# A decoder layer on one core: the router's LayerNorm, transposes and logits of four of eight token tiles moved among self-attention's last output products

## The chip, the core and the metric

The kernel runs on one core of a Trainium2 chip. The metric is the device time of one execution in microseconds. Engines are named as in the profile: PE (TensorE, matmul), PEld (its weight loads), DVE (VectorE), ACT (ScalarE), POOL (GpSimd), SP (SyncE, which here only issues DMAs).

## The reference

The layer works on x of shape (32, 32, 512), that is 1024 tokens of 512 numbers, in three steps with a residual each:

```python
x = x + cross_attention(layernorm(x), ctx_512, ...)
x = x + self_attention(layernorm(x), wq, wk, wv, wo)     # 16 heads of 128, 4 key heads, causal
x = x + routed_moe(layernorm(x), gate_w, w0, w1, wo)

def _routed_moe(x, gate_w, w0, w1, wo):                  # E = 8 experts, K = 2, M = 1024
    logits = jnp.einsum('td,de->te', x, gate_w)
    top_logits, top_idx = jax.lax.top_k(logits, K)
    top_w = jax.nn.softmax(top_logits, axis=-1)
    cw = jnp.zeros((T, E), dtype=x.dtype).at[jnp.arange(T)[:, None], top_idx].add(top_w)
    out = jnp.zeros_like(x)
    for e in range(E):
        h = jax.nn.silu(x @ w0[e]) * (x @ w1[e])
        out = out + cw[:, e:e + 1] * (h @ wo[e])
```

The change touches the end of self-attention and the start of the third step.

## The kernel before, in words

Tokens lie in NT = 8 tiles of 128, `sh.x` in SBUF, one token to a partition. Large products are made of three passes each (lines 62 to 66): both operands are split in a high and a low part, the high part written by ScalarE as a rounding copy, the low part by VectorE or GpSimd as a subtraction (`split_lo`, line 57, and `write_lo`, line 1243). So each transposed or loaded operand costs a copy on ScalarE and a subtraction on VectorE or GpSimd.

**Self-attention** (`self_attention`, line 872) goes over four key heads j. The order of the work is a list of steps written by hand (lines 920 to 930); each engine walks through the same list and does what is its own. Products go to a ring of six PSUM banks (line 906), `job` numbers the steps that use it, and a step waits until the bank's user six jobs before has been emptied. For each j the output product of the eight tiles, `("out", j, t)`, is twelve matmuls of 512 columns, and VectorE adds the bank to `sh.x` (line 1066). For the last j it also takes the tile's statistics for the next LayerNorm (line 1069, which calls line 97). Tiles 4 to 7 stand at the end of the list with nothing between them. SP loads weights in this block and nothing else, GpSimd makes one copy per j.

The **LayerNorm** class (line 74) keeps statistics per tile. `variance` (line 99) aggregates them, `take_root` (line 106) is ScalarE's square root, `power` (line 111) is five small dependent steps on VectorE, `apply` (line 122) writes a normed tile.

A barrier of all engines ends each block (line 942 for self-attention's). **The expert block** (`moe`, line 1153) then does in this order:

1. LayerNorm of all eight tiles on VectorE into `xn`, which borrows the buffers of weight pieces 4 and 5 (line 1174). SP writes the normed tiles to DRAM (line 1259), between the loads of the first expert's six weight pieces, and x itself to `out` (line 1255).
2. TensorE transposes a tile (line 1623), ScalarE copies it (line 1386, two buffers), TensorE multiplies it with the gate for 8 logits per token (line 1555), tile by tile in turn, since `logits(t - 1)` follows the transposes of t. Between them ScalarE casts the first weight pieces (line 1387).
3. The routing, in two groups of tiles, `GROUPS = ((0, 6), (6, 8))` (line 1164). `choose` (line 1412) on VectorE: top two, gap, indices, one-hot. `rank` (line 1558) on TensorE counts earlier tokens of the same expert. `find_place` (line 1435) on VectorE computes each token's slot and builds matrices; `to_rows` (line 1565) on TensorE multiplies them, four matmul instructions to a tile, so that the ids and weights of every slot come out in order. VectorE runs choose(0), find_place(0), choose(1), find_place(1). Then the ids (line 1514) and the tables of how many tiles each expert has (lines 1519 to 1541).
4. GpSimd splits weight pieces 0, 1 and 2 as soon as ScalarE has cast them (line 1317), waits for the ids, gathers the rows of the first expert tile from DRAM (line 1322), then x of the same tokens from `out` (line 1324), then the rows of the second tile, and splits pieces 4 and 5 (line 1327). Each gather is a small copy of ids and an indirect DMA. VectorE splits piece 3 (line 1545).
5. Twenty expert tiles in loops (`over_tiles`, line 1226). In each, TensorE needs pieces 0 to 5 in turn (line 1603), the transposed rows of the next tile (line 1607), and GpSimd gathers and scatters.

`xT_ready` is raised when TensorE has transposed gathered rows (line 1576), `table_done` when the tables stand (line 1541), `lo_done[p]` when weight piece p is split.

## Time and profile before

| | |
|---|---|
| device time, three runs | 1110.66, 1112.89, 1116.3 us, median 1112.89 |
| the profiled execution's own time | 1114.81 us |
| its span, first to last instruction | 1113.0 us |
| PE busy | 1019.0 us, 92% of the span |
| DVE busy | 606.3 us, 54% |
| ACT busy | 387.7 us, 35% |
| POOL busy | 336.7 us, 30% |
| mean granted clock of PE, of full speed | 0.949 |

The stages of the span: cross-attention and its preparation up to about 402 us, self-attention up to 693.9 us, the expert block from there to the end. In an answer in order of time a line gives start and duration in us, engine, source line, operation, out<-in by tile names (s_ is self-attention's, f_ the expert block's, r_ln the router's LayerNorm), the shape, how many instructions the line merges, and in brackets the time that the engine sat idle before it with what released it. A line such as L59 or L1245 is that of a helper. PEclk is the granted clock as a share of full speed, 1.00 for 2.4 GHz and 0.50 for 1.2 GHz.

### The profile page before, as it was taken

To read this page: it belongs to the slowest core of one execution; us is meant where nothing else is said; L and a number is where in the kernel's file an instruction comes from. 1 tells how busy PE (TensorE), PEld (TensorE's weight loads), DVE (VectorE), ACT (ScalarE), POOL (GpSimd) and SP (SyncE) were. 2 spreads that over 40 slices of the span, in tenths; PEclk is the share of its full clock that TensorE was granted. 3 is DMA by queue.
4 is the path that set the end of the run, shared out by engine and by line. 5 is a ranking of instruction groups with operands and counts; after the bars stand their busy time and mean duration, and the time that the engine had idled before them with its cause. 6 is when DMAs were issued, how large, how long until landed. Compare 5 with 4: busy or idle time off the path is not lost. (4 is left out here: it accounts for less than half of the span.)

```text
span 1113.0 us, 15780 instructions
## 1 busy us (share of the span) xinstructions
PE 1019.0 (92%) x5766; PEld 851.9 (77%) x5767; DVE 606.3 (54%) x1024; ACT 387.7 (35%) x734; POOL 336.7 (30%) x256
## 2 busy tenths in 40 slices
PE   9799999995799969999999988749999999999997
PEld 8788888884468858878787876748888888788886
DVE  3747877885533244473736456461276545567271
ACT  3356757673222121120202111331245425345241
POOL 0248675852010000000000000343164552566262
PEclk9799999998799979999999999559999999999999
DMA  9413324433842031100011000943165653576300
GB/s 333 134 39 86 106 89 112 106 86 104 302 152 77 36 131 48 39 28 29 30 48 39 1 1 1 381 140 131 41 201 196 216 185 123 181 249 203 121 23 25
DMA packets 76148, 127.23 MB, mean 114 GB/s; under 512 B 12375, under 2 KB 25399, under 8 KB 75072
## 3 DMA queue, kind: packets, MB, share of 16 engines
q1 hardware_dynamic: 70176, 111.84, 30.7%
q0 software_dynamic: 4880, 12.59, 3.5%
q10 hardware_dynamic: 1040, 2.10, 0.6%
q8 instruction: 33, 0.54, 0.2%
q14 instruction: 19, 0.16, 0.0%
HBM read 112.03 MB, written 17.89 MB: 117 GB/s over the span
## 5 line engine op out<-in xcount | busy, mean ns | idle before, releaser
L64 PE MATMUL f_up<-f_w_hi,f_xT_lo 128*128 128x512 f32 x320 | 130.0, 406 | 1.4 <-DVE f_xT_lo L59 1.4
L66 PE MATMUL f_up<-f_w_hi,f_xT_hi 128*128 128x512 f32 x320 | 126.2, 394 | 0.0
L65 PE MATMUL f_up<-f_w_lo,f_xT_hi 128*128 128x512 f32 x320 | 125.7, 393 | 0.0
L1245 POOL TENSOR_TENSOR f_w_lo<-f_raw,f_w_hi 128x2048 fp32r<-128x2048 f32 x19 | 101.5, 5365 | 49.6 <-ACT f_w_hi L1340 49.6
L1340 ACT CAST f_w_hi<-f_raw 128x2048 fp32r<-128x2048 f32 x48 | 91.7, 1913 | 35.4 <-PE f_up L66 18.3
L1245 DVE TENSOR_TENSOR f_w_lo<-f_raw,f_w_hi 128x1024 fp32r<-128x1024 f32 (+1 forms) x57 | 99.8, 1781 | 3.1 <-issue 1.9
L970 POOL COPY s_v<-s_v_all 128x1024 f32<-128x1024 f32 x4 | 4.2, 1044 | 320.0 <-PE s_ring L66 320.0
L610 ACT ACTIVATE x_attn<-x_score,x_negmax 128x257 f32<-128x257 f32 x128 | 59.0, 474 | 50.1 <-DVE x_negmax L638 50.0
L59 DVE TENSOR_TENSOR f_hT_lo<-f_hT,f_hT_hi 128x512 fp32r<-128x512 f32 x40 | 27.6, 691 | 81.2 <-ACT f_hT_hi L1354 81.2
L66 PEld LDWEIGHTS f_up<-f_w_hi,f_xT_hi 128*128 128x128 f32 x320 | 60.8, 190 | 13.6
L64 PEld LDWEIGHTS f_up<-f_w_hi,f_xT_lo 128*128 128x128 f32 x320 | 60.8, 190 | 13.2 <-DVE f_xT_lo L59 1.8
L65 PEld LDWEIGHTS f_up<-f_w_lo,f_xT_hi 128*128 128x128 f32 x320 | 61.0, 191 | 11.8
L1354 ACT CAST f_hT_hi<-f_hT 128x512 fp32r<-128x512 f32 x40 | 23.5, 587 | 133.0 <-PE f_hT L1588 133.0
L64 PE MATMUL f_y_bank<-f_w_hi,f_hT_lo 128*128 128x512 f32 x160 | 62.3, 390 | 1.5 <-DVE f_hT_lo L59 1.5
L66 PE MATMUL f_y_bank<-f_w_hi,f_hT_hi 128*128 128x512 f32 x160 | 62.3, 390 | 0.0
L65 PE MATMUL f_y_bank<-f_w_lo,f_hT_hi 128*128 128x512 f32 x160 | 62.2, 389 | 0.0
L579 POOL TENSOR_TENSOR x_attn<-x_attn,x_recip 128x1024 f32<-128x1024 f32 x32 | 60.6, 1893 | 0.0
L64 PE MATMUL s_ring<-s_woT_hi,s_o_lo 128*128 128x512 f32 x128 | 51.9, 405 | 2.3 <-DVE s_o_lo L59 2.3
L64 PE MATMUL s_ring<-s_xT_hi,s_wqT_lo 128*128 128x512 f32 x128 | 51.9, 405 | 0.0
L64 PE MATMUL o_acc<-o_wm_hi,o_c_lo 128*128 128x512 f32 x128 | 49.9, 390 | 1.7 <-DVE o_wm_lo L59 1.7
L1501 DVE SCALAR_TENSOR_TENSOR ctx_tile<-f_y_bank,f_weight,ctx_tile 128x512 f32<-128x512 f32 x20 | 14.9, 746 | 66.7 <-DMA ctx_tile<-out,f_id_now 36.5
L988 ACT CAST s_woT_hi<-s_ring 128x512 fp32r<-128x512 f32 x16 | 9.4, 587 | 117.9 <-PE s_ring L1108 117.9
(285 smaller groups left out, 2601.8 us busy)
## 6 DMA issues: line engine op xcount, KB each, us to landing
f_raw<-in_w SPq DMA_DIRECT2D x32, 1024.0 KB, 5.1
f_raw<-in_ffn_wo SPq DMA_DIRECT2D x16, 1024.0 KB, 7.4
x_end_all<-last_key_weights SPq DMA_DIRECT2D x32, 256.0 KB, 3.4
o_raw<-ctx_out SPq DMA_DIRECT2D x8, 1024.0 KB, 4.8
ctx_out<-ctx_tile SPq DMA_DIRECT2D x22, 256.0 KB, 3.6
p_wq<-in_Wq SPq DMA_DIRECT2D x4, 1024.0 KB, 10.2
x_raw<-in_ctx SPq DMA_DIRECT2D x32, 128.0 KB, 2.9
o_wo<-in_Wo SPq DMA_DIRECT2D x4, 1024.0 KB, 9.9
```

The source lines that it names most:

```text
L59: return nc.vector.tensor_tensor(out, value, hi.bitcast(F32), ALU.subtract)
L64: nc.tensor.matmul(out, lhs_lo, rhs_hi, start=first, stop=False)
L65: nc.tensor.matmul(out, lhs_hi, rhs_lo, start=False, stop=False)
L66: return nc.tensor.matmul(out, lhs_hi, rhs_hi, start=False, stop=last)
L579: nc.gpsimd.tensor_tensor(attn[:, at, :, 0:LC * P], attn[:, at, :, 0:LC * P], recip[:, at].unsqueeze(2).to_broadcast([P, 4, LC * P]), ALU. ...
L610: nc.scalar.activation(attn[:, n % THREE, g], score[g][:, 0:L], ACT.Exp, bias=negmax[:, n % THREE, g:g + 1], accum_out=total[:, n % THREE, ...
L970: nc.gpsimd.tensor_copy(v[:, :, :], v_all[:, :, j * P:(j + 1) * P]).then_inc(v_done, 1)
L988: nc.scalar.copy(woT_hi[:, s[2]], bank[:, :]).then_inc(hi_done, 1)
L1245: return engine.tensor_tensor(w_lo[:, p, at], raw[:, p, at], w_hi[:, p, at].bitcast(F32), ALU.subtract)
L1340: nc.scalar.copy(w_hi[:, p], raw[:, p]).then_inc(hi_done[p], 1)
L1354: nc.scalar.copy(hT_hi[:, u], hT_bank[u][:, :].rearrange("p (q t) -> p q t", q=QH)).then_inc(hT_hi_done, 1)
L1501: v.scalar_tensor_tensor(base, y_bank[:, :], weight[:, bass.ds(c, 1)], base, ALU.mult, ALU.add).then_inc(y_added, 1)
```

## The change

Self-attention's step list ends otherwise for the last key head: variance and root of tiles 0 to 3 (`var`), output product 4, `pow` (the five small steps and the four normed tiles, into `rows_n`, which lies in `ctx_tile`), product 5, transposes of tiles 0 and 1 (`rows`, in the ring, copied by ScalarE), product 6, logits of 0 and 1, transposes of 2 and 3, product 7, logits of 2 and 3. The logits go to `sh.logit_bank`, a PSUM bank that was self-attention's second score bank and is the expert block's first bank for transposed h. SP stores each tile of x as soon as its last product is added, and the four normed tiles. A bank of the ring that a `rows` step used is freed by ScalarE's semaphore.

In the expert block the LayerNorm, transposes and logits are of tiles 4 to 7, all transposes ahead of all logits. The groups are of four tiles each; VectorE runs choose(0), choose(1), find_place(0), find_place(1), TensorE both ranks ahead of `to_rows(0)`. GpSimd splits piece 0 before the ids, piece 1 after the first two gathers and the tables, and gathers the second tile's rows behind that; VectorE splits pieces 2 and 3. Piece 4 no longer waits for the transposes. The second expert's loads wait for the first transposed rows.

```diff
@@ self_attention, steps
-            steps += [("out", j, 3)] + more[DCH + 3:] + [("out", j, t) for t in range(NT // 2, NT)]
+            steps += [("out", j, 3)] + more[DCH + 3:]
+            if j + 1 < KVH:
+                steps += [("out", j, t) for t in range(NT // 2, NT)]
+        steps += [("var", 0, AHEAD), ("out", j, 4), ("pow", 0, AHEAD), ("out", j, 5), ("rows", 0), ("rows", 1), ("out", j, 6)]
+        steps += [("logit", 0), ("logit", 1), ("rows", 2), ("rows", 3), ("out", j, 7), ("logit", 2), ("logit", 3)]
@@ self_attention, sync
+                for t in range(5):
+                    store_x(t)
+                for t in range(4):
+                    store_rows(t)
+                store_x(5)
+                store_x(6)
...
+                store_x(7)
@@ self_attention, scalar
+                    if s[0] == "var":
+                        route_ln.take_root(act, *s[1:])
+                    elif s[0] == "rows":
+                        t = s[1]
+                        act.wait_ge(ready, job[s] + 1)
+                        nc.scalar.copy(rows_T[:, t], ring[job[s] % NB][:, :].rearrange("p (c t) -> p c t", c=DCH)).then_inc(rows_copied, 1)
@@ self_attention, vector
+                    if s[0] == "var":
+                        route_ln.variance(dve, *s[1:])
+                    elif s[0] == "pow":
+                        route_ln.power(dve, *s[1:])
+                        for t in range(*s[1:]):
...
+                            route_ln.apply(t, rows_n[:, t % NR], sh.x[:, t]).then_inc(row_done, 1)
@@ self_attention, tensor
+                    if s[0] == "rows":
+                        pe.wait_ge(row_done, s[1] + 1)
+                        for c in range(DCH):
+                            mm = nc.tensor.transpose(bank[:, c * P:(c + 1) * P], rows_n[:, s[1] % NR, c * P:(c + 1) * P], sh.ident[:, :])
+                    elif s[0] == "logit":
+                        t = s[1]
+                        pe.wait_ge(sh.const_in, 48)
+                        pe.wait_ge(rows_copied, t + 1)
+                        for c in range(DCH):
+                            mm = nc.tensor.matmul(sh.logit_bank[:, t * E:(t + 1) * E], rows_T[:, t, c], sh.gate[:, c],
+                                                  start=c == 0, stop=c == DCH - 1)
+                        mm.then_inc(sh.logits_ready, 1)
@@ moe
-    GROUPS = ((0, 6), (6, NT))
+    GROUPS = ((0, AHEAD), (AHEAD, NT))
@@ moe, sync
-                load(0, 0)
-                sp.dma_start(out_d.rearrange("(n p) d -> p n d", p=P), sh.x[:, :, :]).then_inc(x_out, 16)
-                load(0, 1)
-                for t in range(NT):
-                    sp.wait_ge(xn_done, t + 1)
-                    sp.dma_start(sh.xn_dram[t * P:(t + 1) * P], xn[:, t]).then_inc(xn_out, 16)
-                load(0, 2)
+                for p in range(3):
+                    load(0, p)
+                for t in range(AHEAD, NT):
+                    sp.wait_ge(xn_done, t - AHEAD + 1)
+                    sp.dma_start(sh.xn_dram[t * P:(t + 1) * P], xn[:, t - AHEAD]).then_inc(xn_out, 16)
                 load(0, 3)
-                sp.wait_ge(turned, NT)
-                sp.wait_ge(xn_out, 16 * NT)
                 load(0, 4)
+                sp.wait_ge(turned, NT - AHEAD)
+                sp.wait_ge(xn_out, 16 * (NT - AHEAD))
                 load(0, 5)
+                sp.wait_ge(xT_ready, 1)
                 for e in range(1, E):
@@ moe, gpsimd
-                for p in range(3):
-                    lo(0, p)
+                lo(0, 0)
                 pool.wait_ge(ids_done, 1)
...
                 gather_base(0, slice(0, 1))
+                pool.wait_ge(table_done, 1)
+                lo(0, 1)
                 pool.wait_ge(xT_ready, 1)
                 gather_rows(1, slice(1, 2))
@@ moe, scalar
-                    if t in (4, 6):
-                        hi(0, t // 2 - 2)
...
+                hi(0, 0)
+                for a, (t0, t1) in enumerate(GROUPS):
+                    act.wait_ge(gap_done, a + 1)
+                    nc.scalar.activation(ratio[:, t0:t1], gap[:, t0:t1], ACT.Exp).then_inc(ratio_done, 1)
+                    if a == 0:
+                        hi(0, 1)
@@ moe, vector
-                for a in range(len(GROUPS)):
-                    choose(a)
-                    find_place(a)
+                choose(0)
+                choose(1)
+                find_place(0)
+                find_place(1)
...
-                dve.wait_ge(hi_done[3], 1)
-                write_lo(v, 3, 0, 2).then_inc(lo_done[3], 1)
+                for p in (2, 3):
+                    dve.wait_ge(hi_done[p], 1)
+                    write_lo(v, p, 0, 2).then_inc(lo_done[p], 1)
@@ moe, tensor
-                for t in range(NT):
-                    pe.wait_ge(xn_done, t + 1)
...
+                for t in range(AHEAD, NT):
+                    pe.wait_ge(xn_done, t - AHEAD + 1)
...
                     mm.then_inc(turned, 1)
-                    if t >= 1:
-                        logits(t - 1)
-                logits(NT - 1)
+                for t in range(AHEAD, NT):
+                    logits(t)
                 pe.wait_ge(ones_done, 1)
                 rank(0)
+                rank(1)
                 to_rows(0)
-                rank(1)
```

## Rows read from the trace of the kernel before

**Rows 1.** Stages: busy us (instructions) of PE, PEld, DVE, ACT, POOL; PEclk, DMA share, GB/s

```profile
690.00:694.00 4.00, 2.12 (x10) 1.42 (x8) 2.21 (x4) 0.07 (x1) 0.08 (x1) 1.00 0.00 0
694.00:697.20 3.20, 0.00 (x0) 0.02 (x1) 2.56 (x16) 1.42 (x2) 1.05 (x3) 0.75 0.56 142
697.20:717.40 20.20, 20.07 (x96) 19.75 (x96) 7.14 (x29) 9.77 (x12) 7.82 (x2) 0.50 1.05 386
...
747.60:753.60 6.00, 6.00 (x14) 4.74 (x15) 2.12 (x1) 4.58 (x4) 5.62 (x2) 0.50 0.64 188
```

**Rows 2.** PE in order of time: start, us, instruction, idle time before it and releaser

```profile
697.21 1.94 PE L1623 MATMUL f_up<-ident,f_raw 128*128 128x128 f32 x8 [5.09 <-DVE f_raw L123]
...
713.85 3.42 PE L1555 MATMUL f_hT<-gate,f_xnT 128*128 128x8 f32 x16
```

**Rows 3.** DVE at the end of self-attention and the start of the expert block, same view

```profile
692.88 0.69 DVE L97 BATCH_NORM_STATS2 r_ln_stats<-x_res 128x6 f32<-128x512 f32 x1
694.05 0.64 DVE L102 BATCH_NORM_AGGREGATE r_ln_mv<-r_ln_stats 128x2 f32<-128x6 f32 x8 [0.48 <-PEq L942]
```

**Rows 4.** ACT, table load of the root and first weight cast, same view

```profile
693.93 1.28 ACT L109 ACT_TABLE_LOAD   x1 [14.09 <-PEq L942]
...
707.22 1.90 ACT L1340 CAST f_w_hi<-f_raw 128x2048 fp32r<-128x2048 f32 x1
```

**Rows 5.** DVE in the routing, first group of six tiles, same view

```profile
713.23 0.21 DVE L1416 COPY f_logit<-f_hT 128x48 f32<-128x48 f32 x1 [12.96 <-PE f_hT L1555]
...
714.01 0.17 DVE L1420 TENSOR_TENSOR f_gap<-f_top 128x6 f32<-128x6 f32 x1
...
715.04 3.60 DVE L1424 CAST f_chosen<-f_top_at 128x12 f32<-128x12 uint32 x1
...
720.30 0.16 DVE L1446 TENSOR_SCALAR f_den<-f_ratio 128x6 f32<-128x6 f32 x1
...
721.68 0.21 DVE L1451 TENSOR_TENSOR f_place<-f_xT_bank,numbers 128x48 f32<-128x48 f32 x1 [0.79 <-PE f_xT_bank L1563]
```

**Rows 6.** DVE in the routing, second group of two tiles, and the ids

```profile
727.53 0.17 DVE L1416 COPY f_logit<-f_hT 128x16 f32<-128x16 f32 x1
...
729.40 0.16 DVE L1446 TENSOR_SCALAR f_den<-f_ratio 128x2 f32<-128x2 f32 x1
...
733.65 0.17 DVE L1451 TENSOR_TENSOR f_place<-f_up,numbers 128x16 f32<-128x16 f32 x1 [3.70 <-PE f_up L1563]
733.86 0.97 DVE L1453 TENSOR_TENSOR f_pick<-f_one_hot,f_place 128x32 f32<-128x32 f32 x1
...
739.68 0.22 DVE L1514 TENSOR_SCALAR f_unfilled<-f_y_bank 128x64 f32<-128x64 f32 x1 [2.16 <-PE f_y_bank L1569]
```

**Rows 7.** PE in the routing, same view

```profile
727.66 5.49 PE L1569 MATMUL f_y_bank<-x_res 128*128 128x128 f32 x24 [6.08 <-DVE x_res L1461]
...
733.19 0.37 PE L1563 MATMUL f_up<-f_earlier,f_ones 128*128 128x16 f32 x2
...
737.57 2.07 PE L1569 MATMUL f_y_bank<-x_res 128*128 128x128 f32 x8 [3.79 <-DVE x_res L1461]
745.06 1.11 PE L1575 MATMUL f_xT_bank<-ident,ctx_tile 128*128 128x128 f32 x4 [5.42 <-DMA ctx_tile<-normed_rows,f_id_next]
```

**Rows 8.** POOL, splits beside the routing, same view

```profile
714.11 4.50 POOL L1245 TENSOR_TENSOR f_w_lo<-f_raw,f_w_hi 128x2048 fp32r<-128x2048 f32 x1 [0.38 <-ACT f_w_hi L1340]
730.26 4.53 POOL L1245 TENSOR_TENSOR f_w_lo<-f_raw,f_w_hi 128x2048 fp32r<-128x2048 f32 x1 [11.65 <-ACT f_w_hi L1340]
```

**Rows 9.** PE in the first expert tile, same view

```profile
758.70 0.60 PE L1575 MATMUL f_xT_bank<-ident,ctx_tile 128*128 128x128 f32 x4
...
768.25 0.39 PE L64 MATMUL f_y_bank<-f_w_hi,f_hT_lo 128*128 128x512 f32 x1
```

**Rows 10.** Line 1245: engine, instructions, ns minimum/median/maximum, first and last start

```profile
L1245 DVE TENSOR_TENSOR f_w_lo<-f_raw,f_w_hi x57: 1210/1217/5651, 747.4 to 1072.2; 128x1024 fp32r<-128x1024 f32 x56, 128x2048 fp32r<-128x2048 f32 x1
L1245 POOL TENSOR_TENSOR f_w_lo<-f_raw,f_w_hi x19: 4503/5585/5608, 709.2 to 1076.7; 128x2048 fp32r<-128x2048 f32 x19
```

More of the change, by code:

```diff
@@ L49 @@
 MASKED = -3.0e38
+AHEAD = 4
 NUMBERS = 2 * E + P + E * T // P + 2 * NT + MAXTILE + 8 + T // P
@@ L903, in self_attention @@
         wvT_lo = o_lo[:, 0:2, :].rearrange("p g t -> p (g t)").rearrange("p (c n) -> p c n", c=DCH)
-        ln = sh.self_norm
+        ln, route_ln = sh.self_norm, sh.route_norm
+        rows_n = sh.ctx_tile[:, :, :].rearrange("p h t -> p (h t)").rearrange("p (n d) -> p n d", d=D)
+        NR = 4
+        rows_T = qT[:, :, :, :].rearrange("p b g s -> p (b g s)")[:, 0:AHEAD * D].rearrange("p (n c t) -> p n c t", n=AHEAD, c=DCH)
         NB = 6
         ring = [ctx.enter_context(nc.psum_tensor(f"s_ring{n}", [P, BANK], F32)) for n in range(NB)]
-        score = [ctx.enter_context(nc.psum_tensor(f"s_score{n}", [P, BANK], F32)) for n in range(HALVES)]
+        score = [ctx.enter_context(nc.psum_tensor("s_score0", [P, BANK], F32)), sh.logit_bank]
         wq_in, wk_in, wo_in, wv_in, mask_in = (sem(n) for n in ("wq_in", "wk_in", "wo_in", "wv_in", "mask_in"))
@@ L962, in _, with store_x, store_rows @@
                     sp.dma_start(wo[:, :, :], wo_d[j]).then_inc(wo_in, 16)
+                out_d = A["out"].rearrange("b s d -> (b s) d")
+                def store_x(t):
+                    sp.wait_ge(free, by_dve["out", KVH - 1, t] + 1)
+                    sp.dma_start(out_d[t * P:(t + 1) * P], sh.x[:, t]).then_inc(sh.x_out, 16)
+                def store_rows(t):
+                    sp.wait_ge(row_done, t + 1)
+                    sp.dma_start(sh.xn_dram[t * P:(t + 1) * P], rows_n[:, t % NR]).then_inc(sh.rows_out, 16)
+                for t in range(5):
[4 more added lines that the diff above has]
+                store_x(6)
+                for t in range(4, AHEAD):
+                    store_rows(t)
+                store_x(7)
             @block.gpsimd
@@ L966, in _ @@
                 for j in range(KVH):
-                    pool.wait_ge(free, job["v", NT - 1] + 1)
+                    pool.wait_ge(free, by_dve["v", NT - 1] + 1)
                     pool.wait_ge(ready, job["kT", j, 0] + 1)
@@ L1067, in _ @@
                         if j == KVH - 1:
-                            dve.wait_ge(free, job[s] + 1)
-                            sh.route_norm.statistics(sh.x[:, t], t)
+                            dve.wait_ge(free, by_dve[s] + 1)
+                            route_ln.statistics(sh.x[:, t], t)
             @block.tensor
@@ L1078, in _ @@
                               "v": lambda: ("xT", NT - 1), "kT": lambda: ("wkT", s[1], DCH - 1), "qT": lambda: ("wqT", s[1], DCH - 1)}.get(s[0])
-                    settled = [] if source is None else [job[source()]]
-                    emptied = [] if n is None or n < NB else [n - NB]
+                    settled = [] if source is None else [by_dve[source()]]
+                    emptied = [] if n is None or n < NB or jobs[n - NB] in by_act else [by_dve[jobs[n - NB]]]
                     if settled or emptied:
                         pe.wait_ge(free, max(settled + emptied) + 1)
-                    if s[0] == "xT":
+                    if n is not None and n >= NB and jobs[n - NB] in by_act:
+                        pe.wait_ge(rows_copied, by_act[jobs[n - NB]] + 1)
+                    if s[0] == "rows":
[10 more added lines that the diff above has]
+                        mm.then_inc(sh.logits_ready, 1)
+                    elif s[0] == "xT":
                         pe.wait_ge(xn_done, s[1] + 1)
@@ L1203, in moe @@
         up = [ctx.enter_context(nc.psum_tensor(f"f_up{n}", [P, BANK], F32)) for n in range(UP)]
-        hT_bank = [ctx.enter_context(nc.psum_tensor(f"f_hT{n}", [P, BANK], F32)) for n in range(2)]
+        hT_bank = [sh.logit_bank, ctx.enter_context(nc.psum_tensor("f_hT1", [P, BANK], F32))]
         y_bank, xT_bank = (ctx.enter_context(nc.psum_tensor(f"f_{n}_bank", [P, BANK], F32)) for n in ("y", "xT"))
@@ L1503, in _ @@
                 dve.sem_inc(y_added, 1)
-                ln.variance(dve, 0, NT)
-                ln.power(dve, 0, NT)
-                for t in range(NT):
-                    ln.apply(t, xn[:, t], sh.x[:, t]).then_inc(xn_done, 1)
+                ln.variance(dve, AHEAD, NT)
+                ln.power(dve, AHEAD, NT)
+                for t in range(AHEAD, NT):
+                    ln.apply(t, xn[:, t - AHEAD], sh.x[:, t]).then_inc(xn_done, 1)
                 dve.wait_ge(const_in, 48)
                 then(v.memset(earlier[:, 0], 0.0))
-                for a in range(len(GROUPS)):
-                    choose(a)
-                    find_place(a)
+                choose(0)
+                choose(1)
+                find_place(0)
+                find_place(1)
                 dve.wait_ge(ids_ready, 1)
@@ L1668, in decoder_layer @@
         project_context(nc, A, sh)
+        sh.logit_bank = ctx.enter_context(nc.psum_tensor("logit_bank", [P, BANK], F32))
+        sh.x_out, sh.rows_out, sh.logits_ready = (ctx.enter_context(nc.semaphore(n)) for n in ("x_out", "rows_out", "logits_ready"))
         self_attention(nc, A, sh)
```

42 lines of the change are left out of this document (22 added, 20 removed).

## The prediction

> **What bounds the kernel now.** The chain of waits was read first: until 692 us and again from 748 us it is nearly all TensorE, and between them it passes through LayerNorm, logits, routing tables and a gather. The stages of that stretch come next [rows 1]: what a reader is to see there is that TensorE works under its full clock of 2.4 GHz at the end of self-attention, that the granted clock falls to half within the idle 5.09 us behind the last output product, and that the 20 us of transposes and logits are then run at 1.2 GHz with PE busy all the time. The third view is each engine in order of time. TensorE's last output product ends at 692.12 (697.21 less the idle 5.09), [rows 2]; VectorE's last statistics end at 693.57 and the expert block starts at 693.93 [rows 3, 4]. First transposes 697.21, VectorE's first routing step 713.23, the ids 739.68 [rows 2, 5, 6]. From the block's start to the ids it is 45.75 us, and every link is a dependency, so what leaves this stretch leaves the span. From the ids on (gather, first product, expert tiles) TensorE is again the bound.
>
> **The change, part by part.** I follow one time, the start of the ids step, A being the start of the expert block.
>
> *Self-attention grows.* TensorE gets sixteen transposes and the logits of four tiles. At half clock eight transposes lie 0.22 us apart each (1.94 us with the tail of the last) and a logit matmul costs 3.42/16 = 0.213 us [rows 2]. At full clock I take half of each: 16 x 0.11 = 1.76 us, 32 x 0.107 = 3.4 us. The bounds for the logits are 3.4 and, if they don't follow the clock, 6.8 us; two small matmuls at a higher granted clock took 0.37 us with their tail [rows 7], which is nearer the half. The first transposes wait for VectorE. Between output products 4 and 5 of this last head group VectorE adds and takes statistics (1.45 us, the time from 692.12 to 693.57), then scales: from the root's end at 695.4 (693.93 + 1.28 + 0.21, the last an estimate from the load's end and the next step) to the first transposes at 697.21 is 1.75 us. That is 3.3 us against some 2.7 us of a product of twelve matmuls (ten ran in the last 2.12 us [rows 1]), so a wait of about 0.6 us (bounds 0 and 1.5). The sum is 5.8 us: TensorE ends at 697.9. VectorE's last add and statistics now lie beside the last two tiles' logits (1.7 us against 1.45), so of its 1.45 us tail nothing is left. A moves from 693.93 to 697.9 + 0.36 = 698.3, that is +4.4 us. ScalarE's root table load of 1.28 us [rows 4] moves to where ScalarE is idle, four copies likewise. SP gets eight stores of x and four of rows, in a queue that has nothing else behind the wait, while DMA moves nothing [rows 1]; only the last store of x stands close to the block's end, beside the last logits. I cost them at nothing; were SP's last issue uncovered it would be some 0.5 us. VectorE's four row writes are in front of the add of product 5, whose bank is wanted only by product 7.
>
> *LayerNorm of four.* From A to the first transposes it was 3.28 us [rows 2, 4]. Four aggregates fewer are 0.32 us [rows 3], and the load is gone if the table stays: 2.96 (3.28 if it doesn't).
>
> *Transposes and logits of four.* No longer interleaved, all at half clock: 16 x 0.22 + 32 x 0.213 = 3.5 + 6.8 us. The logits end at A + 13.3 instead of A + 19.3 for the first group of six (713.23) and A + 23.4 for all. VectorE chooses for the first four beside them, at no cost.
>
> *Choosing and placing.* For six tiles the choice took 7.07 us, 713.23 to 720.30, of which the cast stood 3.60 us instead of under 0.2 [rows 5]. For two it took 1.87 us [rows 6]. Without that stall six are 3.64, and four, half way, 2.76. Placing took 727.66 - 720.30 - 0.79 = 6.57 us for six and 737.57 - 729.40 - 3.70 - 0.80 = 3.67 us for two [rows 5 to 7], so 5.1 for four; the 0.80 is what the pick stood too long. The matrices of sixteen rows take 3.8 us, between 5.49 for 24 and 2.07 for eight [rows 7]; the first sixteen run beside the second placing, the second sixteen don't.
>
> *The stall.* Both long instructions ended with a split on GpSimd: the cast at 718.64, the split at 718.61; the pick at 734.83, the split at 734.79 [rows 5, 6, 8]. The new order keeps one such meeting. ScalarE copies the last tile's transposes after the second tile's logits, A + 9.9 to 10.4, casts the first weights in 1.90 us [rows 4], and GpSimd splits them from A + 12.4 to 16.95. VectorE's second choice starts at A + 13.4, its subtraction of the gap, of two operands in SBUF as the pick is, at A + 14.15. By the row of the pick it stands until 16.95: 2.8 us. Then 2.0 us are left of the choice: A + 19.0. The bounds are no stall (A + 16.2) and this one; were the cast alone held, A + 18.2.
>
> By the Trainium skill, SBUF — State Buffer, section "SBUF: two separate sides", a VectorE instruction with two SBUF inputs and a GpSimd one that reads SBUF exclude each other for their whole length, whoever starts first. That speaks against the part of the change that is to free VectorE: it would leave a stall of 2.8 us, and the gain would be 8.2 us and not 9.0 (cast alone held) or 11.0 (none).
>
> *The end of the routing.* Two placings, A + 19.0 + 10.2 = 29.2, then 3.8 us of TensorE: the ids at A + 33.0 = 731.4, against 739.68. **The gain is 8.2 us**: 12.7 less in the expert block, 4.4 more in self-attention, with rounding.
>
> *Behind the ids.* GpSimd's second split starts after the tables and the second gather issue, 5.4 us behind the ids, and takes 4.5, to 9.9. VectorE splits pieces 2 and 3 (each 2.3 us, an estimate from two halves of 1.21 [rows 10]) at 9.9 and 12.4, GpSimd's second row gather starts between them at 12.2. The first gather's rows were transposed 5.4 us after the ids step and 4.9 after it could start [rows 6, 7]; the second's come by 17.1 and are wanted at 758.70 - 739.68 = 19.0 [rows 9]. GpSimd's splits of pieces 4 and 5 end at 19.2 and 23.8; the second is wanted at 768.25 - 739.68 = 28.6 [rows 9]. So none of it costs, with 1.9 and 4.8 us to spare. The loads of expert 1 now wait for the first transposed rows; they are wanted over a tile later. The first product starts at half clock as before: 14 matmuls in 6 us [rows 1].
>
> The sum is against the profiled execution's 1114.8 us: 1106.6. The median of the runs is 1112.9, 1.9 lower; on it the forecast is **1104.7 us**.
>
> **The rivals.**
> *More is gained*: TensorE's clock is back at 2.4 GHz in the second four's transposes and logits, since it now idles 3.4 us and not 5.1 before them: their 10.3 us become 5.2. The stalled split moves ahead with them, so the ids come some 4.5 us sooner: 1100.2. Or VectorE isn't held: 2.8 us, 1101.9. For it: the clock was still at full in part of the stretch in which it fell, 0.75 on average over 3.2 us [rows 1]. Against: TensorE's last work before the idle time is logits, and the clock was at half through 20 us that were half logits [rows 1].
> *Little is left*: the logits cost as much in self-attention as here (+3.4), or the clock falls there and output product 7 too runs at half (+2.7). One gives 1108.1, both 1110.8. For it: logits keep PE busy, yet the clock doesn't rise under them [rows 1]. Against: they come two tiles at a time, between dense products.
> *Slower*: GpSimd becomes the bound of the first tile. Everything it did before the ids bar one split it now does behind them, beside VectorE's splits. Line 1245 on VectorE takes 1.21 us free and 5.65 held [rows 10]. If id copy, gather issue and both splits of 4 and 5 were each held 4.4 us, piece 5 comes 17.8 late, 13.0 after its slack: 4.8 us slower than before, 1117.7. It decides from 13.0 us of lateness on. Against: GpSimd's own longest is 5.61 where 4.50 is free, 1.1 us each [rows 10].
> *The change doesn't do what it says*: the root's table is loaded again and the split that meets VectorE stays; the one is 0.3 us, the other in the forecast.
>
> **How the numbers follow.** Forecast 0.62 (gain 6 to 10.5 us), more gained 0.14, little left 0.20, slower 0.04. A measurement of this kernel can tell 0.5%, 5.6 us, from no change. The first two cases are faster by more, and a little of the third: 0.77. Most of the third and a part of the fourth lie within: 0.20. Slower by more: 0.03. The range reaches from the more-gained case, 1099.5, to the little-left one's, 1110.5; about one in seven is left out.
>
> **What would show it.** The chain should have the expert block start near 698.3 and the ids step near 731.4. Line by line: transposes of the rows in self-attention about 0.11 us each and logits 0.11; the last output product at full clock; the second four's transposes at half clock; the gap's or the cast's instruction ending with a GpSimd split; two matrix stretches of sixteen of 3.8 us, the first hidden; the first product 7.9 us behind the ids step, with no wait for a split in the first tile. The forecast is wrong if self-attention grows by more than 6 us, if the clock is up in the logits of the expert block, or if TensorE waits in the first tile for GpSimd.

## The result, and the profile after

| | before | after |
|---|---|---|
| device time, eleven runs each, median | 1115.18 us (1110.66 to 1117.03) | 1106.41 us (1103.81 to 1110.25) |
| ratio, with its 95% interval | | 0.9928 (0.991 to 0.9946) |
| span of the profiled execution | 1113.0 us | 1104.7 us |
| mean granted clock of PE | 0.949 | 0.960 |
| start to the expert block (A) | 693.93 | 697.96 |
| A to the ids step | 45.75 | 31.31 |
| ids step to the end | 373.32 | 375.43 |

The change makes the kernel faster by 0.7% (0.5 to 0.9), 8 us. The forecast was 1104.7 us and a gain of 8.2 us; the profiled execution took 1106.4 us against the 1106.6 forecast for it. (The 1104.7 was counted down from 1112.89 us, the median of the first three runs of the kernel before; of eleven it is 1115.18.) The last three rows, which add up to the spans, are how the two traces are compared: +4.03, -14.44, +2.11, in sum -8.30. The gain forecast was +4.4, -12.7 and 0. The first is as forecast, and the other two are off by 1.7 and 2.1 us in opposite directions; most of the experiments went to them. One of the six executions of a kernel below (e9) took 2013.66 us, nearly twice the others' time, and stands in no median or ratio here.

After, PE in order of time (columns as in [rows 2]):

```profile
690.34 1.84 PE L1140 MATMUL logit_bank<-gate,s_qT 128*128 128x8 f32 x16
692.04 1.07 PE L1134 MATMUL s_ring<-ident,ctx_tile 128*128 128x128 f32 x8
...
695.71 1.84 PE L1140 MATMUL logit_bank<-gate,s_qT 128*128 128x8 f32 x16
701.08 3.65 PE L1684 MATMUL f_up<-ident,f_raw 128*128 128x128 f32 x16 [3.53 <-DVE f_raw L124]
704.52 6.84 PE L1618 MATMUL f_hT<-gate,f_xnT 128*128 128x8 f32 x32
...
722.15 3.79 PE L1632 MATMUL f_y_bank<-x_res 128*128 128x128 f32 x16 [3.96 <-DVE x_res L1522]
...
727.18 2.05 PE L1632 MATMUL f_y_bank<-x_res 128*128 128x128 f32 x16 [1.02 <-DVE x_res L1522]
734.61 1.12 PE L1638 MATMUL f_xT_bank<-ident,ctx_tile 128*128 128x128 f32 x4 [5.37 <-DMA ctx_tile<-normed_rows,f_id_next]
...
749.75 0.66 PE L1638 MATMUL f_xT_bank<-ident,ctx_tile 128*128 128x128 f32 x4 [2.74 <-DMA ctx_tile<-normed_rows,f_id_next]
```

The same kind of matmul stands at two speeds. The sixteen logit matmuls inside self-attention take 1.84 us, the 32 of the expert block 6.84, nearly twice as much for one. The matrices of sixteen take 3.79 us and then 2.05. The granted clock says why, in the stages after (columns as in [rows 1]):

```profile
690.00:694.00 4.00, 4.00 (x32) 3.75 (x31) 1.39 (x2) 1.07 (x2) 0.00 (x0) 1.00 0.40 149
...
698.00:701.00 3.00, 0.00 (x0) 0.00 (x0) 2.43 (x12) 0.20 (x1) 1.09 (x3) 0.71 0.70 178
699.00:700.00 1.00, 0.00 (x0) 0.00 (x0) 0.62 (x5) 0.20 (x1) 0.09 (x1) 0.63 0.92 94
701.00:711.20 10.20, 10.12 (x48) 10.15 (x49) 3.86 (x25) 4.90 (x6) 0.70 (x1) 0.50 1.04 387
720.00:726.00 6.00, 3.85 (x18) 3.85 (x18) 5.66 (x15) 0.00 (x0) 0.00 (x0) 0.50 0.00 0
726.00:730.00 4.00, 2.22 (x17) 1.93 (x17) 1.79 (x7) 0.00 (x0) 0.18 (x1) 0.93 0.00 0
```

Full speed (2.4 GHz) among the output products, down to half within the 3.53 us in which TensorE waits for LayerNorm (the line 699.00:700.00 is the one microsecond of the line above it in which it falls), half through the transposes and logits, and full again just behind the first matrices.

VectorE at the stall and up to the ids, and behind it GpSimd from its split there to the second row gather, after:

```profile
711.40 0.19 DVE L1477 COPY f_logit<-f_hT 128x32 f32<-128x32 f32 x1 [6.19 <-PE f_hT L1618]
...
712.03 3.00 DVE L1481 TENSOR_TENSOR f_gap<-f_top 128x4 f32<-128x4 f32 x1
...
717.00 0.16 DVE L1507 TENSOR_SCALAR f_den<-f_ratio 128x4 f32<-128x4 f32 x1
...
722.02 0.16 DVE L1507 TENSOR_SCALAR f_den<-f_ratio 128x4 f32<-128x4 f32 x1
...
729.27 0.22 DVE L1576 TENSOR_SCALAR f_unfilled<-f_y_bank 128x64 f32<-128x64 f32 x1 [2.14 <-PE f_y_bank L1632]
```

```profile
710.50 4.50 POOL L1305 TENSOR_TENSOR f_w_lo<-f_raw,f_w_hi 128x2048 fp32r<-128x2048 f32 x1 [11.41 <-DMA normed_rows<-f_raw]
...
734.67 4.56 POOL L1305 TENSOR_TENSOR f_w_lo<-f_raw,f_w_hi 128x2048 fp32r<-128x2048 f32 x1
739.17 2.27 POOL L1349 COPY f_id_next<-f_ids 128x1 int32<-128x1 int32 x1
742.29 2.22 POOL L1345 DMA_INDIRECT ctx_tile<-normed_rows,f_id_next  x1 [0.85 <-POOL f_id_next L1349]
```

A subtraction of four numbers per partition, 0.17 us when free, stands for 3.00 and ends at 715.03, with the split that ends at 715.00. The last two lines belong to the second row gather. Its id copy, one element per partition and 0.18 us before the change (746.24), takes 2.27 and ends at 741.44, a hold that was in the forecast. The last line wasn't: the issue of the gather takes 2.22 where the one before the change took 1.02 (747.28).

The chain of waits, after, from the ids on (start, length, what):

```profile
733.62 1.02 POOL ctx_tile L1345
734.67 4.56 POOL f_w_lo L1305
739.23 2.21 POOL f_id_next L1349
741.58 0.58 issue
742.29 7.42 DMA ctx_tile<-normed_rows,f_id_next
749.75 0.66 PE f_xT_bank L1638 x4
```

The chain no longer runs through TensorE's first tile: it goes over GpSimd to the second gather, whose rows take 7.42 us from issue to landing, where the first gather's took 3.6.

### The profile page after: what moved, and what is told of

It reads as the page before. It is cut to its first block and busy times, and to the rows that moved or that the text cites. A ratio compares the mean times of both kernels' runs of the same rounds, so it can differ in the third digit from the quotient of the medians.

```text
span 1104.7 us, 15796 instructions
## 1 busy us (share of the span) xinstructions
PE 1011.1 (92%) x5766; PEld 845.2 (77%) x5767; DVE 609.7 (55%) x1031; ACT 388.0 (35%) x735; POOL 334.6 (30%) x255
## 5 line engine op out<-in xcount | busy, mean ns | idle before, releaser
L1305 POOL TENSOR_TENSOR f_w_lo<-f_raw,f_w_hi 128x2048 fp32r<-128x2048 f32 x18 | 96.0, 5355 | 34.1 <-ACT f_w_hi L1401 22.6
L1305 DVE TENSOR_TENSOR f_w_lo<-f_raw,f_w_hi 128x1024 fp32r<-128x1024 f32 (+1 forms) x58 | 104.1, 1826 | 3.1 <-issue 1.9
L67 PEld LDWEIGHTS f_up<-f_w_hi,f_xT_hi 128*128 128x128 f32 x320 | 60.6, 189 | 13.3
L66 PE MATMUL o_acc<-o_wm_lo,o_c_hi 128*128 128x512 f32 x128 | 50.5, 395 | 0.0
L67 PE MATMUL o_acc<-o_wm_hi,o_c_hi 128*128 128x512 f32 x128 | 50.4, 394 | 0.0
```

Source lines behind the costliest of these rows:

```text
L66: nc.tensor.matmul(out, lhs_hi, rhs_lo, start=False, stop=False)
L67: return nc.tensor.matmul(out, lhs_hi, rhs_hi, start=False, stop=last)
L1305: return engine.tensor_tensor(w_lo[:, p, at], raw[:, p, at], w_hi[:, p, at].bitcast(F32), ALU.subtract)
```

## The experiments

Ratios are to the kernel before on the same chip, with 95% intervals. The first row is that of the result. Three chips served for the others; the kernel before took 1113.05 us on the first (e1 to e4), 1116.72 on the second (e5 to e8) and 1111.58 on the third (e9 to e11). The last columns are of one profiled execution each. Self-attention's part is the same program in all but e5, and yet A lies between 696.95 and 703.25, so whole spans can't be compared to a few us. The columns behind A vary less, but not by nothing: e8 and e9 are one program, and differ by 1.8 us from A to the ids and by 2.1 behind them. Smaller differences in a column are believed here only where single lines show them.

| kernel | median us | ratio | A | A to ids | ids to end |
|---|---|---|---|---|---|
| after | 1106.41 | 0.9928 (0.991, 0.9946) | 697.96 | 31.31 | 375.43 |
| e1_cast_early | 1104.47 | 0.9912 (0.9882, 0.9942) | 698.74 | 28.51 | 375.85 |
| e2_gather_first | 1108.02 | 0.9955 (0.9931, 0.9979) | 698.18 | 31.32 | 374.60 |
| e3_loads_later | 1103.66 | 0.9918 (0.9894, 0.9943) | 697.03 | 31.31 | 370.36 |
| e4_splits_before | 1112.11 | 0.9995 (0.9972, 1.0018) | 698.58 | 39.29 | 371.93 |
| e5_splits_alone | 1115.28 | 0.9987 (0.9967, 1.0008) | 700.99 | 41.67 | 374.54 |
| e6_cast_and_loads | 1104.83 | 0.9904 (0.9868, 0.994) | 701.12 | 28.50 | 371.68 |
| e7_keep_busy | 1106.91 | 0.9920 (0.989, 0.9949) | 696.95 | 28.75 | 373.70 |
| e8_place_early | 1102.28 | 0.9867 (0.9822, 0.9911) | 703.25 | 23.23 | 374.62 |
| e9_place_early_again | 1098.97 | 0.9886 (0.9861, 0.9911) | 700.83 | 25.00 | 372.57 |
| e10_busy_start | 1099.32 | 0.9889 (0.987, 0.9909) | 699.04 | 25.35 | 372.71 |
| e11_busy_before_product | 1099.72 | 0.9888 (0.9862, 0.9913) | 701.27 | 25.01 | 372.72 |

### What holds the gap's subtraction

ScalarE casts the first weights two tiles earlier, so that GpSimd's split is over before VectorE's second choice:

```diff
@@ moe, scalar, behind the copy of tile t's transposes
+                    if t == AHEAD + 1:
+                        hi(0, 0)
...
-                hi(0, 0)
```

> The changed kernel with one line of ScalarE moved: the cast of weight piece 0 stands between the copies of the second four's second and third transposed tiles instead of behind the fourth, so GpSimd splits piece 0 while VectorE waits for logits. Theory (the gap's subtraction stood 3.00 us because GpSimd's split 710.50 to 715.00 held what both need in SBUF): the gap takes about 0.17 us, the ids step comes 2.8 us after-block-start sooner (28.5 instead of 31.3 us after the block's start), and the whole gains some 2.8 us. Rival (the subtraction waited for something else, the exponential table or a DMA): the gap still takes about 3 us and the ids step stays at 31.3.

The split ran at 706.31 for 4.51 us, and then, in VectorE's order of time in this kernel:

```profile
712.82 0.17 DVE L1482 TENSOR_TENSOR f_gap<-f_top 128x4 f32<-128x4 f32 x1
```

0.17 instead of 3.00, and the ids 2.80 us sooner. So the cause of the stall is the split's place in time, and its price in the routing is what the forecast gave it. The expectation had some 2.8 us for the whole as well; by medians no gain over the changed kernel can be told from its interval: behind the ids nothing had been mended, TensorE still sat idle for 1.99 us before the second rows.

### What delays the second row gather

Two edits of one place each. e2 gives GpSimd the gather before the split of piece 1:

```diff
@@ moe, gpsimd
-                pool.wait_ge(table_done, 1)
-                lo(0, 1)
                 pool.wait_ge(xT_ready, 1)
                 gather_rows(1, slice(1, 2))
+                pool.wait_ge(table_done, 1)
+                lo(0, 1)
```

> The changed kernel with GpSimd's second row gather ahead of its split of piece 1. Theory (the gather came late because it stood behind the split and VectorE's splits then held GpSimd): its issue takes 1.0 instead of 2.2 us, TensorE's idle 2.74 us before the second transposed rows goes, but the split of piece 1 ends 14.5 us behind the ids step where TensorE wants it at 12.9, so that TensorE waits about 1.6 us for it instead; net 1 to 3 us less behind the ids. Rival (the gather is slow by itself or by TensorE's clock): the idle time stays where it was.

e3 leaves GpSimd alone and lets SP start the loads of the second expert only when the second gather's rows are in:

```diff
@@ moe, sync
-                sp.wait_ge(xT_ready, 1)
+                sp.wait_ge(rows_in, 32)
                 for e in range(1, E):
```

> The changed kernel with expert 1's loads held until the second row gather has landed. Two theories of why that gather took 7.4 us from issue to landing instead of 3.3: A, GpSimd was held while it wrote the descriptors, 1.2 us, and the rest is the DMA queues being full of expert 1's loads: then issue stays 2.2 us and the landing comes after 4.5 us, the idle 2.74 us before the second transposed rows goes to nothing, and the time behind the ids falls by 2 to 4 us. B, all of it is GpSimd being held: then landing stays near 7.4 us and the idle time stays.

In e2 the gather was issued in 1.03 us and landed 4.8 us later than its issue, and no wait stood before the second rows. In their place TensorE waited for the weights, since the split now came behind the gather and beside VectorE's two. PE in e2:

```profile
744.03 0.80 PE L65 MATMUL f_up<-f_w_hi,f_xT_lo 128*128 128x512 f32 x1 [2.18 <-POOL f_w_lo L1305]
```

A wait had been exchanged for another of nearly its size; of the 5 us that e3 found e2 has 0.8, less than the 1 to 3 expected, and its ratio, 0.9955, is no better than the changed kernel's. In e3 GpSimd's two lines are those of the changed kernel, 2.26 and 2.22 us, so the hold is still there; yet the rows landed 4.4 us from issue, not 7.4. The stages of that stretch, first the changed kernel, then e3:

```profile
737.00:744.00 7.00, 6.87 (x24) 5.58 (x25) 6.59 (x3) 4.83 (x4) 6.14 (x3) 0.77 0.91 316
744.00:750.00 6.00, 3.26 (x16) 2.41 (x15) 0.69 (x1) 0.00 (x0) 5.97 (x3) 1.00 0.98 367
```

```profile
737.00:744.00 7.00, 7.00 (x28) 5.64 (x27) 6.21 (x3) 3.95 (x4) 6.11 (x4) 0.83 0.00 0
744.00:750.00 6.00, 6.00 (x32) 5.05 (x31) 1.02 (x3) 1.28 (x3) 6.00 (x2) 1.00 0.63 207
```

With the second expert's loads the DMA engines are busy 91 to 98% of the time (316 to 367 GB/s) while the gather is under way; without them they were idle up to its landing. The gather's 7.4 us are thus about 3.2 for itself (4.4 less the hold), 1.2 in which GpSimd is held by VectorE, and 3.0 that come of the loads. Two other profiles say how much that last part varies. In e4, below, the issue isn't held (1.02 us) and the rows still take 7.9 us; in e2 the loads run too, and they take 4.8. Whether the rows wait in line behind loads or share the DMA engines with them isn't shown. TensorE had no wait before the second rows in e3, they were transposed 17.63 us behind the ids step instead of 20.48, and the stretch to the end is 5.1 us shorter. Of these 5.1, 2.85 is the rows' time and about 1.4 the clock: behind its 2.74 us of idle time in the changed kernel TensorE ran seven matmuls 0.43 us apart, and in e3 0.23. By the third tile's rows the difference is 4.5 us (39.85 behind the ids step against 35.37); the rest comes later and isn't placed. The ratio's interval overlaps with the changed kernel's, so the gain is shown by stage, not by the median.

### What each part of the change is worth

e4 undoes the splits alone (GpSimd splits pieces 0 to 2 ahead of the ids, VectorE piece 3), e5 makes them alone on the kernel before, together with the wait of the second expert's loads for the first transposed rows:

```diff
@@ moe, gpsimd (e4; e5 is this edit the other way round in the kernel before)
-                lo(0, 0)
+                for p in range(3):
+                    lo(0, p)
                 pool.wait_ge(ids_done, 1)
...
-                pool.wait_ge(table_done, 1)
-                lo(0, 1)
```

> The changed kernel with the part on GpSimd's splits undone: pieces 0, 1 and 2 are split by GpSimd ahead of the ids, VectorE splits piece 3 alone, the second gather has nothing before it. Theory: two more splits of 4.5 us lie beside VectorE's choice and placing, each of them holds a VectorE instruction of two SBUF operands for nearly its length, so the ids step comes 7 to 9 us later (38 to 40 us after the block's start), while the first tile's idle 2.74 us goes; in sum 5 to 7 us slower than the changed kernel. Rival (the splits hold VectorE once only, as before): the ids step comes 1 to 4 us later, and the sum is within 2 us of the changed kernel.

> The kernel before with the split part of the change alone: GpSimd splits piece 0 ahead of the ids, piece 1 after the tables, VectorE pieces 2 and 3, and expert 1's loads wait for the first transposed rows. Theory: the cast of 3.60 us and the pick of 0.97 us fall to their free 0.2 us, so the ids step comes 4.2 us sooner, some 41.5 us behind the block's start instead of 45.76; behind the ids the second gather lands late and costs 2 to 3 us. Sum: 1 to 2.5 us faster than the kernel before, within what can be told from no change. Rival (the two parts need each other: the split of piece 0 meets another instruction of the first choice here): the ids step moves by less than 2 us and the sum is slower by some 2 us.

VectorE in e4, with one GpSimd line behind it:

```profile
712.65 3.00 DVE L1480 TENSOR_TENSOR f_gap<-f_top 128x4 f32<-128x4 f32 x1
...
716.24 3.89 DVE L1484 CAST f_chosen<-f_top_at 128x8 f32<-128x8 uint32 x1
720.16 4.47 DVE L1486 TENSOR_TENSOR f_one_hot<-numbers,f_chosen 128x64 f32<-128x64 f32 x1
```

```profile
711.12 13.43 POOL L1305 TENSOR_TENSOR f_w_lo<-f_raw,f_w_hi 128x2048 fp32r<-128x2048 f32 x3 [11.41 <-ACT f_w_hi L1400]
```

Three splits, three held instructions, one for each; the free durations are 0.17, 0.17 and 0.23. The ids come 7.98 us later, and of these 3.5 come back behind them. LayerNorm, transposes and logits moved without the splits thus gain nothing that can be told (0.9995), nor do the splits moved without them (0.9987): in e5 the ids come 4.1 us sooner, 1.2 are lost behind them to the same late gather (2.49 us of idle time, landing 7.3), and A is 7 us late in that profile, although self-attention is there the program of before. Nothing that can be told isn't nothing: each interval holds a gain of 3 us, and by the stages each has about that (e4: 4.65 us lost at A, 6.46 gained from there to the ids and 1.39 behind them; e5: 4.08 gained before the ids and 1.22 lost behind them). What the two do to each other is plain between A and the ids: the splits' part is worth 7.98 us there with the logits early, and 4.08 with the logits as before. The reason is in the two orders: before the change one of GpSimd's splits met the first choice and one a pick [rows 5, 6, 8], while with the logits early and the splits left where they were all three fall on the one choice.

### Both mended

> The changed kernel with both repairs: the cast of piece 0 early (gap not held) and expert 1's loads behind the landing of the second row gather. Theory: they add up, ids step 28.5 us behind the block's start, no wait for the second transposed rows, span about 1104.7 - 2.8 - 4 = 1097 to 1099 us and a median 5 to 8 us below the changed kernel's. Rival (what the earlier ids give is taken back in the first tile): the time from the ids step to the end stays at 373 us or more and the median is within 3 us of the changed kernel's.

The gap's 0.17 us, the ids at 28.50 us and no wait before the second rows came together, as expected. The time didn't: a median 5 to 8 us below the changed kernel's was expected, and the ratios, 0.9904 and 0.9928, are 2.7 us apart with intervals that overlap. The stretch behind the ids is 1.3 us longer than in e3. That is the clock: in e6 fourteen matmuls of the first product run at half speed, in e3 seven, which at 0.20 us each is 1.4, and the second rows are transposed at 18.99 and not 17.63 us.

### Whether the clock can be kept up

e7 has 26 transposes of the identity at the block's start that nothing reads, while TensorE would wait for LayerNorm:

```diff
@@ moe, tensor
                 pe.wait_ge(const_in, 48)
+                for n in range(26):
+                    nc.tensor.transpose(up[3][:, 0:P], sh.ident[:, :], sh.ident[:, :])
```

> The changed kernel with 26 more transposes of the identity into an unused bank at the start of the expert block on TensorE, about 2.8 us at full clock, where TensorE waits 3.1 us for the LayerNorm; nothing reads them. Theory (the granted clock fell because TensorE was idle): it stays at 2.4 GHz and the second four's transposes and logits take some 5.2 us instead of 10.1, the ids step comes 4 us sooner or more where the held gap moves with the split. Rival (it falls for the logits, which are sparse work): transposes take 1.8 us, then the clock falls within the logits and the gain is under 3 us; if it falls before them anyway, nothing is gained.

PE in e7:

```profile
696.99 4.59 PE L1682 MATMUL f_up<-ident 128*128 128x128 f32 x26 [0.44 <-PEq L953]
701.38 2.06 PE L1686 MATMUL f_up<-ident,f_raw 128*128 128x128 f32 x16
703.27 2.97 PE L1618 MATMUL f_hT<-gate,f_xnT 128*128 128x8 f32 x26
```

One microsecond out of them (stage), and VectorE's cast in the second choice:

```profile
698.00:699.00 1.00, 1.00 (x8) 1.00 (x7) 0.63 (x5) 0.20 (x1) 0.09 (x1) 0.63 0.90 86
```

```profile
708.34 3.87 DVE L1485 CAST f_chosen<-f_top_at 128x8 f32<-128x8 uint32 x1
```

The 26 take 4.59 us and not the 2.8 of full clock, so the clock fell although TensorE had been idle for 0.44 us only. It fell where it falls without them: the microsecond that begins 1.05 us behind A has a mean of 0.63 here, and the one that begins 1.04 behind A has 0.63 in the changed kernel, where TensorE stands idle. So the fall doesn't need the wait for LayerNorm, against the theory; what brings it on isn't shown. What the filler changed is the rise: the clock was back when the 26 ended, sixteen transposes then took 2.06 us and the logits 0.11 us each (26 of the 32 stand in the line). The filler delays the block's transposes by 1.3 us and saves 4.7. But the saving met the stall: the choice came sooner, and GpSimd's split held its cast for 3.87 us. 2.6 us were left before the ids, where 4 were expected, and nothing in the median.

### A version that beats both

e8 takes all of GpSimd's splits out of the routing, lets VectorE place the first four tiles while TensorE does the logits of the second four, gives GpSimd the second gather before any split and keeps e3's edit:

```diff
@@ moe, vector
                 choose(0)
-                choose(1)
                 find_place(0)
+                choose(1)
                 find_place(1)
...
+                dve.wait_ge(hi_done[0], 1)
+                write_lo(v, 0, 0, 2).then_inc(lo_done[0], 1)
                 xT(0)
-                for p in (2, 3):
+                for p in (1, 3):
@@ moe, gpsimd
-                lo(0, 0)
                 pool.wait_ge(ids_done, 1)
...
-                pool.wait_ge(table_done, 1)
-                lo(0, 1)
                 pool.wait_ge(xT_ready, 1)
                 gather_rows(1, slice(1, 2))
+                lo(0, 2)
@@ moe, tensor
                     logits(t)
+                    if t == AHEAD:
+                        rank(0)
```

(The ratio of the first group is taken on ScalarE between the copies of the block's second and third tile.)

> The changed kernel with the first four's placing done while the second four's logits run: rank(0) behind the first of their logits, the exponential of the first group behind ScalarE's second copy, VectorE in the order choose, place, choose, place. No split on GpSimd ahead of the ids: VectorE splits piece 0 behind the tables, pieces 1 and 3 behind the transposed rows, GpSimd gathers the second rows first and then splits 2, 4 and 5; expert 1's loads behind the second gather. Theory: logits end 14.3 us behind the block's start, second choice ends at 17, second placing at 22, ids step at 25.9 instead of 31.3, nothing waits in the first tile for longer than 1 us: span 1094 to 1097 us. Rival (with less work between, the weights of the first tile come late): TensorE waits 2 us or more in the first tile for pieces 2 or 4, and the span is above 1098.

> The kernel of e8_place_early once more, so that two further edits stand against it on one chip. Theory: its gain of 1.3% (interval 0.8 to 1.8) is real; ratio 0.985 to 0.989, 23.2 us from the block's start to the ids. Rival: it was chance of few runs, and its ratio is that of e6_cast_and_loads, 0.990 or above.

With both sets of runs it stands at 0.987 and 0.989 of the kernel before: 1.1 to 1.3% faster, against 0.7 for the change. In both profiles neither gap nor cast is held (0.17 us). The spans of the profiles, 1101.1 and 1098.4 us, miss the 1094 to 1097 that were expected of e8: A stood at 703.25 and 700.83, and behind the ids the two took 4.3 and 2.2 us longer than e3. The two profiles of this one program differ by 1.8 us from A to the ids, and PE's order of time shows why. In e8's run, then in e9's:

```profile
709.46 0.96 PE L1622 MATMUL f_hT<-gate,f_xnT 128*128 128x8 f32 x8
```

```profile
707.40 1.71 PE L1622 MATMUL f_hT<-gate,f_xnT 128*128 128x8 f32 x8
```

The clock rose sooner in the one than in the other, with the same work and the same 3.53 us of waiting ahead of it. Behind the ids the second gather's issue still takes 2.9 us beside VectorE's splits, and TensorE waits 0.54 and 0.29 us for GpSimd's split.

Two fillers on top, again transposes that nothing reads: e10 has sixteen at the block's start, e11 forty behind the last matrices.

> e8_place_early with sixteen transposes of the identity at the block's start, which nothing reads. Theory: as in e7_keep_busy the clock is back at 2.4 GHz before the block's own transposes, and these and the logits take half as long; with the rank of the first four tiles and their places moved ahead too, the ids come 2 to 3.5 us sooner than the 23.2 us of e8_place_early. Rival: sixteen are too few (1.8 us of work in 3.1 us), TensorE idles behind them and the transposes and logits run at half clock as before: no change, 23.2 us.

> e8_place_early with forty transposes of the identity, which nothing reads, behind the last matrices of the routing, where TensorE idles 5.4 us until the first gathered rows are there. Theory: the clock stays at 2.4 GHz (40 x 0.11 = 4.4 us of work), and the first product, of which seven matmuls took 0.64 us instead of 0.39 in the changed kernel, starts at full clock: 1.5 to 2 us less from the ids to the end, nothing before. Rival: the clock falls in the 1.4 us between the transposed rows and the first product all the same: nothing gained. A second rival: the first product's later parts then meet splits that aren't ready, and TensorE waits for GpSimd's or VectorE's by what it had gained.

Neither gains: 0.9889 and 0.9888 beside 0.9886. In e10 eight logits took 0.96 us, and the second gap stood 13.54 us behind A instead of 14.93; then the second matrices ran at half clock and gave it back, so that the ids came at 25.35, where 2 to 3.5 us less than 23.2 was expected. PE in e10, then in e9:

```profile
720.58 3.77 PE L1636 MATMUL f_y_bank<-x_res 128*128 128x128 f32 x16 [0.86 <-DVE x_res L1524]
```

```profile
723.74 2.05 PE L1636 MATMUL f_y_bank<-x_res 128*128 128x128 f32 x16 [0.89 <-DVE x_res L1524]
```

In e11 the first rows were transposed at full clock (0.66 us for four, 1.11 in e9), and then the clock fell in the 1.80 us for which TensorE waits for ScalarE and VectorE; the first product's matmuls took 0.63 us as before, as the first rival said.

## Why the prediction was right, and where it wasn't

*Self-attention* grew by 4.03 us where 4.4 was forecast. The wait before the first rows was 0.33 us, not 0.6, the transposes and logits ran at full clock (1.07 us for eight with their tail, 1.84 for sixteen). TensorE's end moved from 692.12 to 697.55, which is 5.4 where the sum said 5.8; the fourth output product had started 0.40 us sooner (680.55 against 680.95), before anything of the change. One pair of profiles would be thin for this, as A alone varies by 6 us, but the distance from product 4's start to A doesn't: 12.97 and 12.98 us in the two profiles without this part of the change (before, e5), 17.36 to 17.42 in the eleven with it. The step is 4.4 us in all of them. The root's table load stands in self-attention (679.47), and none at the block's start.

*LayerNorm, transposes, logits of four*: the first transposes at A + 3.12 (2.96 forecast), the last logit at A + 13.4 (13.3). The clock was at half as forecast, and the first rival with it fell.

*The stall* was forecast by the line: the gap's subtraction, 2.8 us, choice over at A + 19.0. It stood 3.00 and the choice ended at A + 19.04. e1 shows the cause. The trace agrees with the rule of the Trainium skill, SBUF — State Buffer, section "SBUF: two separate sides", that the prediction drew on: the subtraction stands from its start to the end of the split, 3 us for what takes 0.17 free.

*The end of the routing*: two placings took 5.0 and 5.1 us, as forecast. **The first step that failed is the matrices of sixteen rows, 3.8 us each.** The first took 3.79, the second 2.05, at full clock: the price was of two rows of before that both ran at half [rows 7], and the forecast didn't ask what clock these stretches would find, as it did for the transposes and logits. That is the 1.7 us by which the ids came sooner than A + 33.0.

**The second step that failed is what lies behind the ids, "none of it costs", with 1.9 us to spare for the second rows.** Up to 12.2 us it went as written: GpSimd's split ended 9.96 us behind the ids step (9.9), the id copy was held to 12.2 by VectorE's first piece. From there the forecast took the 4.9 us of the first gather. It took 8.3: the issue met VectorE's second piece (2.22 us and not 1.02), and the rows came while the second expert's loads ran, which the change itself had put into that moment. e3 puts 3.0 us on the loads and leaves the hold, 1.2. The margin was too large as well: TensorE wanted the rows at 17.7 and not 19.0, as seven matmuls of the first product ran at half clock, not fourteen. The rows came at 20.48, and the clock fell in the wait. By the third tile's rows the stretch is 3.1 us behind the kernel before (39.85 against 36.73) and 4.5 behind e3; to the end it is 2.1 and 5.1. The prediction's own sign for this, TensorE waiting in the first tile for GpSimd, came in another form: it waited 2.74 us for rows that GpSimd had asked for late, and for no split.

The two misses cancel to 0.4 us, and this is why the sum was nearly met: by luck, as neither has to do with the other. The rival of GpSimd as the bound of the first tile named the right engine and the held instructions, but priced only holds; what decided was a set of loads that the forecast had costed at nothing because their data were wanted a tile later. The 2.22 us of the issue lie beside VectorE's split of piece 3, a subtraction of two SBUF operands. The Trainium skill, SBUF — State Buffer, in the same section, says that GpSimd writes the descriptors of a DMA that it issues, and can't while VectorE runs an operation in a 2-port performance mode. The trace shows such a hold beside a subtraction of two tensors too; in e2, where the issue started before the subtraction, it took 1.03 us.

## What to carry to other kernels

When work is moved to a later place, price the small transfers that are issued beside it by what the DMA engines and the issuing engine do at that moment, not by how they went before. A load that nobody waits for can cost as much as one that somebody does, if it runs beside a small gather that is late; holding it back by a few us is the cheapest edit found here. Two changes can each show no gain alone that the runs can tell and 8 us together, so read such a pair by its stages before dropping either, and price every stretch of matmuls at the clock that it will find.

## What the runs showed of the hardware that wasn't expected

- A one-element copy on GpSimd is held by a VectorE subtraction of two SBUF operands as much as a large one is: 2.26 to 2.28 us instead of 0.18, in six profiles (the changed kernel, e1, e3, e5, e6, e7).
- The issue of an indirect DMA of 128 rows takes GpSimd 1.02 to 1.07 us free (1.22 for the first of a kernel) and 2.2 to 2.9 us beside such subtractions; the second row gather's landing 3.3 to 8.0 us from issue (before, e1), 7.3 to 8.0 in five profiles in which large loads ran beside it and 4.8 in a sixth (e2).
- The granted clock fell to half under transposes that began 0.44 us behind the last matmul (e7), at the same distance from A as with TensorE idle, and one program found it risen at different points of the same work in two profiles (0.96 and 1.71 us for eight logits). Filling TensorE's idle time moved the clock's rise (e7, e10) or a fall (e11), and gained nothing by the median in three kernels.
- The same program up to A took from 696.95 to 703.25 us in profiles of different chips and runs, and that of before 693.93 and 700.99, more than most of the edits are worth.
